# An opening written out per engine: folds amid the first front and scan, weight sums from a streamed reading, weights rounded on ScalarE

## The chip, the cores and the metric

One NeuronCore of a Trainium2 chip runs the whole kernel. The metric is device time in microseconds of one launch. All times below are microseconds from the start of the profiled span unless marked ns.

## What is computed

A pre-norm decoder layer on x of shape [4, 512, 512]: a linear-attention block with data-dependent mixing and a decaying state, a cross-attention block over a context of 64 rows with 16 latent heads, and a feed-forward block whose three weight matrices are made ternary.

```python
x = x + rec_attn(layernorm(x))       # mixes x with its shifted self, state S = S * decay + k v, out r S, group norm, gate, Wo
x = x + cross_attn(layernorm(x), ctx_512)   # q_big = x Wq w_kc_q; scores; softmax; ctx_lat = attn kv w_kc_kv; Wo
x = x + ffn(layernorm(x))

def weight_quant(w):
    scale = 1.0 / jnp.clip(jnp.mean(jnp.abs(w)), EPS)
    wq = jnp.clip(jnp.round(w * scale), -1.0, 1.0) / scale
# ffn: gate = aq(x) wq(w_gate), up = aq(x) wq(w_up); h = silu(gate) * up; out = aq(fwht(h)) wq(w_down)
```

The mean of |w| runs over a whole matrix of 2048 x 512 numbers, so no number of a matrix can be rounded before all of it has been read.

## The kernel before, in words

The kernel is written for the engines by hand: each engine (PE, ACT = ScalarE, DVE = VectorE, POOL = GpSimd, and SP, which only issues transfers) has its own program, and semaphores join them. x is cut into 8 chunks, 2 of 256 rows for each of the 4 batches. A chunk passes three stages: the **front** (norm, transpose, the mixing `mus`, `blend` and `add_x`, the projections w, k, v, r, g), the **scan** with what hangs on it (8 units of state recurrence, group norm, gate, output projection `f_out`), and the **back** (cross-attention and feed-forward). The function `steps` overlaps them: `turn(scan, back, ahead)` works on the scan of one chunk, the back of the chunk before and the front of the chunk after at once. The first two turns are the **opening**: `turn(None, None, (0, 0))` and `turn((0, 0), None, (0, 1))`. Six turns in a hardware loop and two closing ones follow, and none of those is touched by the change.

Two one-time jobs lie in the opening. The **folds**: for each of 8 pairs of heads, `fold(pair)` on PE multiplies the cross-attention weights with each other and with the rotated context, through one of two 1792 KB ring buffers that SP loads (`pairs`, L342). ACT copies intermediate results, DVE copies four "v" tiles into `vst` (L1233) and four "g" tiles into `gst` (L1240), and SP writes them to DRAM scratch in `ship(pair)`: four v transfers of 256 KB (L338), whose DRAM side is 2 x 64 rows of 2 KB, and one g transfer of 1 MB (L345). Pairs 0 to 3 lie in the first front, 4 to 7 amid the scan of chunk 0 (`quantize_now`). The **weights**: for each of the 3 matrices SP loads 4 MB into `wraw` in three parts (L331), ACT sums magnitudes in 8 steps (`magnitudes`, L916), PE totals them (`weight_total`, L494), and DVE makes three passes over each part (`quantize`, L1280, L1282, L1284) into the bf16 tile `wf`. `wf` also holds the ring buffers and `vst`, so it can't be overwritten while these are alive. Part c of the next matrix may only be loaded when part c of the present one is rounded, so the three matrices go one after another, and the front of chunk 1 stands around them.

Each scan unit u needs values repeated over the partitions: `repeat_values` (L370) on SP issues four 128 KB transfers per unit, POOL multiplies them by k (L1741), DVE runs the recurrence (`f_states`, L1395) and multiplies by r (`f_outputs`, L1411), PE reduces (`f_reduce`, L591). Unit u may only be repeated when unit u - 3 has been scanned (`scanned`).

SP issues its transfers strictly in program order on one queue. A wait in SP's program holds back every transfer behind it.

Of the kernel before, what the change touches and what calls it, by code (L numbers as in the profile page):

```python
# [56 lines left out]
def psum_jobs():  # L57
# [27 lines left out]
    return [("pair", NPAIR // 2, around(4, pair)), ("weight", 3, around(4, weight)), ("front", NCH, front),  # L85
# [4 lines left out]
def decoder_layer(nc, x, ctx_t, ctx_roll, pack, pairs, ffn, out):  # L90
    COL, PACK_W = packing()
    ctx = ExitStack()
    with ctx:
# [93 lines left out]
        wraw = area(BK, 8192)  # L187
        thirds = [(4352, 8192), (0, 2176), (2176, 4352)]
        mags = area(BK + 8192, 1024)
        S0 = BK + thirds[0][0]  # L190
# [35 lines left out]
        asum = st[:, 176:184]  # L226
# [46 lines left out]
        def read_out(phase, step, *name):  # L273
# [4 lines left out]
        names = ["const_in", "pack_in", "pack2_in", "ctx_in", "ring0_in", "ring1_in", "g_out0", "g_out1", "v_out0", "v_out1", "raw_in",  # L278
                 "x_in0", "x_in1", "g_in0", "g_in1", "v_in0", "v_in1", "y_out0", "y_out1",
                 "zeroed", "quant", "kv1_done", "kv_done", "prep", "asum_done", "wm_done", "wq_done", "gn2_done", "wv_sum", "wv_mean", "wv_centred",  # L280
# [9 lines left out]
        def steps(eng, turn):  # L290

            turn(None, None, (0, 0))
            turn((0, 0), None, (0, 1))
# [11 lines left out]
        def _(sp):  # L308
# [17 lines left out]
            def load_matrix(m, parts):  # L326
                for c in parts:
                    lo, hi = thirds[c]
                    if m > 0:
                        sp.wait_ge(s["wq_done"], 3 * m - 2 + c)  # L330
                    sp.dma_start(wraw[:, lo:hi], ffn[m, :, lo:hi]).then_inc(s["raw_in"], 16)  # L331


            def ship(pair):
                q, u = pair // 2, pair % 2
                for a in range(4):
                    sp.wait_ge(*read_out("pair", q, f"v{a // 2}{a % 2}", u))
                    sp.dma_start(vd[2 * (a % 2):2 * (a % 2) + 2, 64 * (a // 2):64 * (a // 2) + 64, pair, :],  # L338
                                 vst[u][:, a, :]).then_inc(s[f"v_out{u}"], 16)
                sp.wait_ge(*read_out("pair", q, "g3", u))  # L340
                if pair + 2 < NPAIR:
                    sp.dma_start(ring[u], pairs[pair + 2]).then_inc(s[f"ring{u}_in"], 16)  # L342
                if pair == NPAIR - 1:
                    load_matrix(0, range(0, 1))
# [7 lines left out]
            def repeat_values(n, units, after=None):  # L352
                for u in units:
                    m, vg = u // 4, u % 4
                    if u == 0:

                        if after is not None:
                            sp.wait_ge(*after)
# [20 lines left out]
            def turn(scan, back, ahead):  # L379
# [3 lines left out]
                quantize_now = scan and not back  # L383
                if scan:
                    repeat_values(n, range(4, 6))
                if quantize_now:
                    load_x(*ahead)
                    ship(4)
# [41 lines left out]
        def _(pe):  # L430
# [309 lines left out]
            def turn(scan, back, ahead):  # L740
# [17 lines left out]
                if quantize_now:  # L758
                    fold(4)
# [1150 lines left out]
```

## Time and profile before

| | us |
|---|---|
| median of 3 runs | 1461.55 (1456.05 to 1462.44) |
| the profiled execution, device time | 1456.8 |
| its span | 1455.0 |
| span up to the end of the opening on DVE | 385.7 |

The profiled execution lies 4.75 below the median; of its 1456.8, 1.8 lie outside the span. The opening ends where DVE starts unit 2 of the second scan. In a view by stretch, "DMA share" is the mean busy share of the core's 16 DMA engines, so that one busy engine is 1/16 = 0.0625. In the timeline of SP, "SPq" rows are the issuing of transfers; where the queue is full, issuing itself takes long.

### The profile page before, as it was taken

How to read it: one execution, taken by the hardware profiler on the slowest of the kernel's cores; microseconds unless marked ns; L12 is line 12 of the kernel's file. 1: busy time of each engine (PE TensorE's matmuls, PEld its weight loads, DVE VectorE, ACT ScalarE, POOL GpSimd, SP SyncE). 2: the span in 40 equal slices, each digit the busy share in tenths (PEclk: the TensorE clock that was granted, in tenths of full speed). 3: DMA queues.
4: the chain of work that ended last, by engine and by line, in shares of the span. 5: the costliest groups of instructions: out<-in, count | busy, mean ns of one | idle time of the engine just before them, and what ended most of it. 6: DMA issues, size and time to landing. Idle time of an engine off the chain costs nothing.

```text
span 1455.0 us, 15352 instructions
## 1 busy us (share of the span) xinstructions
PE 1149.8 (79%) x4982; PEld 696.1 (48%) x4982; DVE 909.4 (63%) x1432; ACT 550.4 (38%) x1240; POOL 320.1 (22%) x200
## 2 busy tenths in 40 slices
PE   6972856147588998898989998989899899878665
PEld 3551423035244754574457445744674466435343
DVE  3520843066977686677667857775778677765353
ACT  3110112334143634364436344435444354454442
POOL 1111210012422142215212512151224214301000
PEclk9986886679799999999899999989999999999787
DMA  7444353335221052005200510141024103220000
GB/s 295 153 159 152 102 185 139 110 115 205 89 89 37 16 159 88 1 27 162 74 1 30 174 58 0 46 160 58 1 78 126 58 4 99 87 87 29 15 1 15
DMA packets 63609, 126.77 MB, mean 87 GB/s; under 512 B 5408, under 2 KB 38432, under 8 KB 59040
## 3 DMA queue, kind: packets, MB, share of 16 engines
q1 hardware_dynamic: 61504, 110.98, 22.4%
q10 hardware_dynamic: 2016, 14.68, 3.0%
q8 instruction: 46, 0.75, 0.2%
q14 instruction: 43, 0.35, 0.1%
HBM read 71.12 MB, written 20.97 MB: 63 GB/s over the span
## 4 chain that ended last, share of the span: by engine, by line
PE 38%; DVE 21%; issue 14%; DMA 8%; ACT 7%; POOL 7%; SPq 6%; DVEq 0%; POOLq 0%; ACTq 0%
PE bank L435 17%; PE bank L662 7%; POOL work L1741 4%; DVE work L1395 4%; PE bank L708 3%; DMA wf<-in_pairs 3%; DVE work L1518 3%; DMA work<-work 3%; SPq L338 3%; DVE work L1517 2%; ACT work L916 2%; PE bank L591 2%; DVE work L1350 2%; SPq L370 2%; PE bank L531 2%
## 5 line engine op out<-in xcount | busy, mean ns | idle before, releaser
L435 PE MATMUL bank<-work,wp 128*128 128x256 f32 (+2 forms) x1024 | 247.6, 397 | 32.4 <-DVE work L1350 17.9
L435 PEld LDWEIGHTS bank<-work,wp 128*128 128x128 f32 (+2 forms) x1024 | 188.7, 189 | 86.2 <-issue 45.1
L1395 DVE TENSOR_TENSOR_SCAN work<-bank,work 128x256 f32<-128x256 f32 x256 | 171.3, 733 | 82.0 <-POOL work L1741 77.2
L1741 POOL TENSOR_TENSOR work<-work 128x1024 f32<-128x1024 f32 x64 | 153.2, 2397 | 256.9 <-DMA work<-work 256.9
L435 PE MATMUL bank<-wf,work 128*128 128x512 bf16 (+1 forms) x800 | 195.5, 398 | 11.8 <-issue 4.5
L1732 POOL TENSOR_TENSOR work<-work 128x512 f32<-128x512 f32 x64 | 75.4, 1200 | 400.4 <-DVE work L1350 400.4
L435 PEld LDWEIGHTS bank<-wf,work 128*128 128x128 bf16 (+1 forms) x800 | 81.1, 105 | 119.0 <-issue 22.8
L591 PE MATMUL bank<-work,wp 128*64 128x256 f32 x512 | 77.1, 430 | 58.3 <-DVE work L1366 53.3
L662 PE MATMUL bank<-gv,work 128*128 128x512 f32 x256 | 118.5, 612 | 0.0
L435 PE MATMUL bank<-gv,work 128*128 128x512 f32 x256 | 117.6, 603 | 0.8 <-ACT work L1013 0.6
L1022 ACT ACTIVATE work<-bank,st 128x64 f32<-128x64 f32 x256 | 76.2, 328 | 96.7 <-DVE st L1453 96.7
L1524 DVE TENSOR_REDUCE st<-work 128x1 f32<-128x2048 f32 x16 | 36.6, 2286 | 80.3 <-ACT work L1072 80.3
L591 PEld LDWEIGHTS bank<-work,wp 128*64 128x64 f32 x512 | 34.3, 149 | 108.0 <-issue 56.7
L1518 DVE TENSOR_TENSOR work<-work 128x1024 f32<-128x1024 f32 x64 | 84.9, 1326 | 0.0
L708 PE MATMUL bank<-wp,work 128*128 128x128 f32 x512 | 73.4, 294 | 13.8 <-ACT work L1066 13.8
L1517 DVE TENSOR_TENSOR work<-work 128x1024 f32<-128x1024 f32 x64 | 82.8, 1294 | 1.3
L435 PE MATMUL bank<-wp,work 128*128 128x512 f32 x128 | 64.4, 660 | 23.6 <-POOL work L1755 23.6
L531 PE MATMUL bank<-zx,wp 128*128 128x256 f32 x320 | 76.6, 388 | 7.7 <-ACT zx L945 4.0
L1411 DVE TENSOR_TENSOR work<-work,bank 128x1024 f32<-128x1024 f32 x64 | 78.0, 1218 | 1.6
L662 PEld LDWEIGHTS bank<-gv,work 128*128 128x128 f32 x256 | 49.3, 198 | 57.8 <-issue 57.4
L708 PEld LDWEIGHTS bank<-wp,work 128*128 128x128 f32 x512 | 66.6, 203 | 19.3 <-ACT work L1066 15.6
L1503 DVE TENSOR_TENSOR work<-work,bank 128x512 f32<-128x512 f32 x64 | 41.7, 681 | 52.9 <-ACT work L1057 41.3
(139 smaller groups left out, 1594.4 us busy)
## 6 DMA issues: line engine op xcount, KB each, us to landing
work<-work SPq DMA_DIRECT2D x256, 128.0 KB, 2.4
gv<-g_scratch SPq DMA_DIRECT2D x16, 1024.0 KB, 7.6
wf<-in_pairs SPq DMA_DIRECT2D x8, 1792.0 KB, 17.6
gv<-v_scratch ACTq DMA_DIRECT2D x14, 1024.0 KB, 5.2
v_scratch<-wf SPq DMA_DIRECT2D x32, 256.0 KB
g_scratch<-gv SPq DMA_DIRECT2D x8, 1024.0 KB, 16.5
work<-in_ffn SPq DMA_DIRECT2D x6, 1088.0 KB, 5.0
work<-in_ffn SPq DMA_DIRECT2D x3, 1920.0 KB, 7.0
```

Of the source, the lines that this page charges most:

```text
L435: last = mm(dst, l, r, start=(n == 0), stop=(n == len(pairs_) - 1), **kw)
L531: last = mm(ps[:, C * a:C * a + C], wx2[:, k // 4, (2 * j + a) * P:(2 * j + a) * P + P], zx[:, k, :], start=True, stop=True)
L591: last = mm(ps[64 * i:64 * i + 64, C * (vg // 2):C * (vg // 2) + C], selw[:, 64 * j:64 * j + 64], state[u % 2][:, 2 * i + r, 0:C], start=( ...
L662: last = mm(job.bank[:], cross(n).aT[i][:, h, :], gv[:, h // 4, h % 4, :], start=(h == 0), stop=(h == 7))
L708: last = mm(ps[:, a * P:a * P + P], hT[:, j % 2, a * P:a * P + P], had, start=True, stop=True)
L1022: last = f(cross(n).et[i][:, XL * head:XL * head + XL], job.bank[:, XL * h:XL * h + XL], ACT.Exp, bias=mx[:, q, h:h + 1], accum_out=sm[:, ...
L1395: last = v.tensor_tensor_scan(S[:, vv, 1:C + 1], decay.bank[:, C * m:C * m + C], vrep(n, u)[:, vv, :], S[:, vv, 0:1], ALU.mult, ALU.add)
L1411: v.tensor_tensor(S[:, :, 0:C], S[:, :, 0:C], r.bank[:, C * m:C * m + C].unsqueeze(1).to_broadcast([P, 4, C]), ALU.mult).then_inc(s["rs_re ...
L1517: v.tensor_tensor(dst[:, :, 0, :], src[:, :, 0, :], src[:, :, 1, :], ALU.add)
L1518: v.tensor_tensor(dst[:, :, 1, :], src[:, :, 0, :], src[:, :, 1, :], ALU.subtract).then_inc(s["bfly"], 1)
L1732: g.tensor_tensor(a, a, xT[:, 2 * j:2 * j + 2, 1:C + 1], ALU.add).then_inc(s["mixed"], 1)
L1741: g.tensor_tensor(kv, kv, kT[:, m, :].unsqueeze(1).to_broadcast([P, 4, C]), ALU.mult).then_inc(s["kv_ready"], 1)
```

## The change

The opening becomes a function `opening()` of its own for each engine; `turn` loses its branches `fold_now` and `quantize_now`. All other turns are as before.

- **Folds.** `fold` on PE is cut in two, `fold_in` (up to the qt product) and `fold_out` (the v and g products), and on DVE in `fold_v` and `fold_g`. Pairs 0 to 2 lie in the first front, 3 to 7 amid the scan; `fold_v(7)` and `fold_g(7)` come on DVE behind `f_scaled(0)`. The ring is refilled when `qt` is done (`refill`), no longer when the copies are done, and `repeat_values` for chunk 0 is written between the ships.
- **Sums.** `magnitudes` no longer reads `wraw`. ACT itself issues 24 loads of 1024 columns (512 KB each) into three stage buffers, three ahead, and sums each in place, from the first front to pair 7. One PE product and one DVE step give all three scales.
- **Rounding.** The matrices are read a second time, in 12 pieces of 2048 columns (1 MB) with four buffers; piece 0 is issued ahead of `ship_v(7)`. ACT multiplies and adds the magic number (`round_weights`), DVE does two passes, of which the second reads and writes bf16. Piece j >= 4 waits for DVE's first pass on piece j - 3. SP issues the repeats of units 0 to 3 of chunk 1 behind all 12 pieces.

```diff
-            def load_matrix(m, parts):
...
+            def load_piece(j):
+                if j == 0:
+                    sp.wait_ge(s["asum_done"], NMAG)
+                elif j == 1:
+                    sp.wait_ge(*filled("pair", NPAIR // 2 - 1, "g3", 1))
+                elif j == 3:
+                    sp.wait_ge(s["scanned"], 7)
+                elif j >= 4:
+                    sp.wait_ge(s["wlow"], j - 3)
+                c = PIECE * (j % 4)
+                sp.dma_start(raw[j % 4], ffn[j // 4, :, c:c + PIECE]).then_inc(s[f"raw_in{j % 4}"], 16)
+
+            def refill(pair):
+                q, u = pair // 2, pair % 2
+                sp.wait_ge(*filled("pair", q, "qt", u))
+                sp.dma_start(ring[u], pairs[pair + 2]).then_inc(s[f"ring{u}_in"], 16)
...
+            def load_stage(j):
+                c = MAG * (j % 8)
+                nc.scalar.dma_start(stage[j % 3], ffn[j // 8, :, c:c + MAG]).then_inc(s[f"stage_in{j % 3}"], 16)
+
+            def magnitudes(parts):
+                for j in parts:
+                    act.wait_ge(s[f"stage_in{j % 3}"], 16 * (j // 3) + 16)
+                    f(stage[j % 3], stage[j % 3], ACT.Abs, accum_out=asum[:, j:j + 1]).then_inc(s["asum_done"], 1)
+                    if j + 3 < NMAG:
+                        act.wait_ge(s["asum_done"], j + 1)
+                        load_stage(j + 3)
+
+            def round_weights(parts):
+                for j in parts:
+                    if j == 0:
+                        act.wait_ge(s["wr_done"], 1)
+                    act.wait_ge(s[f"raw_in{j % 4}"], 16 * (j // 4) + 16)
+                    f(raw[j % 4], raw[j % 4], ACT.Identity, bias=magic, scale=wrs[:, j // 4:j // 4 + 1]).then_inc(s["wround"], 1)
...
-                    v.tensor_scalar(a, a, wrs[:, m:m + 1], MAGIC, ALU.mult, ALU.add).then_inc(s["quant"], 1)
...
-                    v.tensor_scalar(a, a, MAGIC + 1.0, MAGIC - 1.0, ALU.min, ALU.max).then_inc(s["quant"], 1)
...
-                    v.tensor_scalar(wf[:, m, lo:hi], a, -MAGIC, None, ALU.add).then_inc(s["wq_done"], 1)
...
+                    v.tensor_scalar(q, raw[j % 4], -MAGIC, 1.0, ALU.add, ALU.min).then_inc(s["wlow"], 1)
+                    ve.wait_ge(s["wlow"], j + 1)
+                    v.tensor_scalar(q, q, -1.0, None, ALU.max).then_inc(s["wq_done"], 1)
```

On SP, from the end of the initial loads to the middle of the scan of chunk 0, the program before reads (`v_scratch<-wf` is a ship of v, `g_scratch<-gv` of g, `wf<-in_pairs` a ring load, `work<-work` the repeats, `work<-in_ffn` the weights):

```order
L338 DMA v_scratch<-wf 2x64x512 x4
L342 DMA wf<-in_pairs 128x3584
L345 DMA g_scratch<-gv 128x4x512
L370 DMA work<-work 128x1x256 x24
L312 DMA xin<-in_x 128x2x512
L338 DMA v_scratch<-wf 2x64x512 x4
L342 DMA wf<-in_pairs 128x3584
L345 DMA g_scratch<-gv 128x4x512
L370 DMA work<-work 128x1x256 x8
```

and in the change, from the ship of pair 1:

```order
L345 DMA v_scratch<-wf 2x64x512 x4
L351 DMA g_scratch<-gv 128x4x512
L339 DMA wf<-in_pairs 128x3584
L373 DMA work<-work 128x1x256 x12
L345 DMA v_scratch<-wf 2x64x512 x4
L351 DMA g_scratch<-gv 128x4x512
L339 DMA wf<-in_pairs 128x3584
L373 DMA work<-work 128x1x256 x4
L345 DMA v_scratch<-wf 2x64x512 x4
L373 DMA work<-work 128x1x256 x4
```

What moved: before, four ships stand ahead of the first repeat and then 24 repeat transfers (units 0 to 5) stand together; now two ships stand ahead of it, and each later unit has one ship of v ahead of it.

On ACT, from the norm of chunk 1 to the loop, before (L916 sums magnitudes, L945 is the tanh of z, L952 that of w, L961 copies k and v, L975 the decay, L988 the gate):

```order
L916 ACTIVATE work,st<-work 128x1024 x8
L937 ACTIVATE work<-bank 128x2x256 x2
L945 ACT_TABLE_LOAD
L945 ACTIVATE zx<-bank 32x256 x5
L916 ACTIVATE work,st<-work 128x1024 x8
L952 ACTIVATE wt<-bank 64x256
L961 ACTIVATE work<-bank 128x512
...
L975 ACTIVATE bank<-work 128x512
L916 ACTIVATE work,st<-work 128x1024 x8
L988 ACTIVATE work<-bank 128x512 x2
```

and in the change (L982 rounds a piece, L1002, L1010, L1017, L1026, L1040 and L1053 are the old L937, L945, L952, L961, L975 and L988):

```order
L982 ACTIVATE work<-work,wp,st 128x2048
L1002 ACTIVATE work<-bank 128x2x256 x2
L982 ACTIVATE work<-work,wp,st 128x2048 x2
L1010 ACT_TABLE_LOAD
L1010 ACTIVATE zx<-bank 32x256 x5
L982 ACTIVATE work<-work,wp,st 128x2048 x2
...
L982 ACTIVATE work<-work,wp,st 128x2048 x3
L1026 ACTIVATE work<-bank 128x512 x2
L1040 ACTIVATE bank<-work 128x512
L982 ACTIVATE work<-work,wp,st 128x2048 x4
L1053 ACTIVATE work<-bank 128x512 x2
```

What moved: the 24 sums are gone from here, and 12 roundings stand in their place, each of which waits for the transfer of its piece.

## Rows read from the trace of the kernel before

**Rows 1.** The page: span and the 40 slices of it.

```profile
span 1455.0 us, 15352 instructions
DMA  7444353335221052005200510141024103220000
```

**Rows 2.** Stretches: busy us per engine, granted clock, DMA share, GB/s.

```profile
0.00:385.70 385.70, 223.59 (x766) 139.33 (x766) 179.85 (x270) 83.99 (x161) 62.62 (x45) 0.81 0.43 156
385.70:1455.00 1069.30, 926.25 (x4216) 556.82 (x4216) 729.60 (x1163) 466.38 (x1080) 257.47 (x156) 0.94 0.19 62
53.00:65.00 12.00, 12.00 (x40) 6.36 (x39) 4.95 (x8) 2.88 (x7) 0.00 (x0) 1.00 0.13 51
396.00:402.00 6.00, 6.00 (x21) 2.56 (x20) 5.86 (x10) 3.77 (x27) 3.01 (x2) 1.00 0.88 286
```

**Rows 3.** Timeline of SP: start us, us, what it issues.

```profile
41.42 21.84 SPq L338 DMA_DIRECT2D v_scratch<-wf  x4
63.31 4.97 SPq L342 DMA_DIRECT2D wf<-in_pairs  x1
68.89 21.23 SPq L338 DMA_DIRECT2D v_scratch<-wf  x4
```

**Rows 4.** DMA issues up to 386: KB each, us from issue to landing.

```profile
wf<-in_pairs SPq DMA_DIRECT2D x8, 1792.0 KB, 17.6
work<-work SPq DMA_DIRECT2D x52, 128.0 KB, 2.5
wp<-in_pack SPq DMA_DIRECT2D x1, 3584.0 KB, 24.6
```

**Rows 5.** Waits up to 386: us in total, times, longest.

```profile
POOL work L1741 <- DMA work<-work: 99.4, 8, 32.2
PE bank L494 <- ACT work L916: 41.2, 3, 27.6
ACT work L916 <- DMA work<-in_ffn: 31.9, 2, 26.8
```

**Rows 6.** Timeline of DVE: start us, us, line, operation, what ended its wait.

```profile
142.88 2.67 DVE L1395 TENSOR_TENSOR_SCAN work<-bank,work 128x256 f32<-128x256 f32 x4 [33.76 <-POOL work L1741]
152.54 0.15 DVE L1415 TENSOR_REDUCE carry<-work 128x4 f32<-128x4 f32 x1
203.74 2.68 DVE L1395 TENSOR_TENSOR_SCAN work<-bank,work 128x256 f32<-128x256 f32 x4
242.50 1.75 DVE L1434 RECIPROCAL work<-work 128x256 f32<-128x256 f32 x1 [0.22 <-ACT work L999]
326.54 2.16 DVE L1284 TENSOR_SCALAR wf<-work 128x3840 bf16<-128x3840 f32 x1
361.83 4.18 DVE L1284 TENSOR_SCALAR wf<-work 128x3840 bf16<-128x3840 f32 x1
385.70 0.15 DVE L1391 TENSOR_REDUCE work<-carry 128x4 f32<-128x4 f32 x1
```

**Rows 7.** Timeline of PE: reduction, variance, output projection, transpose, low rank.

```profile
212.09 1.95 PE L591 MATMUL bank<-work,wp 128*64 128x256 f32 x16
238.87 1.89 PE L435 MATMUL bank<-work,wp 128*128 128x256 f32 x8
250.51 9.24 PE L435 MATMUL bank<-wp,work 128*128 128x512 f32 x16 [9.75 <-POOL work L1755]
259.58 1.03 PE L508 MATMUL bank<-wp,work 128*128 128x128 f32 x8
298.53 5.76 PE L435 MATMUL bank<-work,wp 128*128 128x256 f32 x16 [9.71 <-DVE work L1323]
```

**Rows 8.** Groups of one shape: count, busy us, mean ns of one.

```profile
L1087 ACT ACTIVATE work<-work,wp,st 128x2048 f32<-128x2048 f32 x16 | 33.5, 2092 | 24.8 <-DVE st L1527 24.8
L1534 DVE TENSOR_SCALAR work<-work 128x2048 bf16<-128x2048 f32 x16 | 19.6, 1222 | 8.5 <-ACT work L1087 8.5
L1741 POOL TENSOR_TENSOR work<-work 128x1024 f32<-128x1024 f32 x64 | 153.2, 2397 | 256.9 <-DMA work<-work 256.9
```

More of the change, by code:

```diff
@@ L186, in decoder_layer @@
         gst = [gv[:, u, :, :] for u in range(2)]
[L187 to L190, printed above, removed]
+        NPIECE, PIECE = 12, 2048
+        raw = [area(BK + PIECE * i, PIECE) for i in (1, 2, 3, 0)]
+        NMAG, MAG = 24, 1024
+        stage = [area(BK + MAG * (1 + i), MAG) for i in range(3)]
+        S0 = BK + 4352
         krd = [area(S0 + 512 * u, 512).rearrange("p (b n) -> p b n", b=B) for u in range(2)]
@@ L339, in ship, with ship_g @@
                                  vst[u][:, a, :]).then_inc(s[f"v_out{u}"], 16)
+            def ship_g(pair):
+                q, u = pair // 2, pair % 2
                 sp.wait_ge(*read_out("pair", q, "g3", u))
[L341 to L344, printed above, removed]
                 sp.dma_start(gd[:, pair, :, :].rearrange("b p n -> p b n"), gst[u]).then_inc(s[f"g_out{u}"], 16)
@@ L412, in turn @@
                         load_v(n, scan[0], half)
-                if not scan and not back:
-                    for pair in range(4):
-                        ship(pair)
                 if ahead:
-                    repeat_values(number(ahead), range(0, 4), (s["asum_done"], 24) if quantize_now else None)
+                    repeat_values(number(ahead), range(0, 4))
                 if back:
@@ L741, in turn @@
                 n, k, p = number(scan), number(back), number(ahead)
-                fold_now, quantize_now = not scan and not back, scan and not back
                 cross_now = scan and back
@@ L794, in turn @@
                     f_out(n)
-                if fold_now:
-                    fold(0)
                 if back:
@@ L876, in _ @@
             pe.wait_ge(s["kv_done"], 1)
-            steps(pe, turn)
+            steps(pe, opening, turn)
         @block.scalar
@@ L1097, in turn @@
                 n, k, p = number(scan), number(back), number(ahead)
-                fold_now, quantize_now = not scan and not back, scan and not back
                 cross_now = scan and back
@@ L1544, in turn @@
                 n, k, p = number(scan), number(back), number(ahead)
-                fold_now, quantize_now = not scan and not back, scan and not back
                 cross_now = scan and back
@@ L1713, in _ @@
+            steps(ve, opening, turn)
         @block.gpsimd
@@ L1791, in turn, with opening @@
                     f_products(p, range(0, 1))
-            steps(gp, turn)
+            def opening():
+                f_delta(0)
+                for path in ("w", "v", "r", "g"):
+                    add_x(0, path)
+                f_products(0, range(0, 6))
+                f_bonus(0, 0)
+                f_products(0, range(6, 8))
+                f_bonus(0, 1)
+                f_gated(0)
+                f_delta(1)
+                for path in ("w", "v", "r", "g"):
+                    add_x(1, path)
+                f_products(1, range(0, 1))
+            steps(gp, opening, turn)
 SCORES = [(0, 0), (1, 0), (0, 1), (1, 1)]
```

417 lines of the change are left out of this document (263 added, 154 removed).

## The prediction, made before the change was run

> **What bounds the kernel now.** I read the stretches first. The part up to the end of the opening takes 385.7 of 1455.0 and everything behind it 1069.3 [rows 1, 2]. The change touches the first part alone, so the forecast is a new length for 385.7. In it the engines are mostly idle (PE 224, DVE 180, ACT 84 busy of 386) while the transfers move 156 GB/s, against 62 later. So I looked for waits and then for transfers.
>
> The waits [rows 5] say: POOL waits 99.4 in all for the repeated values, PE 41.2 for the magnitude sums, ACT 31.9 for the raw weights. The first scan starts at 142.88, after DVE idled 33.8 for POOL [rows 6]. So repeats that land late hold the first scan, and the one-at-a-time reading of the matrices holds the second front.
>
> Why the repeats land late is in SP's timeline [rows 3]. Four ships of v take 21.84 and 21.23 merely to be issued, a ring load 4.97, and the ships of two neighbouring pairs start 68.89 - 41.42 = 27.47 apart. The queue is full. But the 16 transfer engines are not: in a stretch in which nothing but ships of v is under way the DMA share is 0.13 and the rate 51 GB/s [rows 2]. 0.13 of 16 is two engines, with 25.5 GB/s each. A 256 KB ship of v thus takes 262144 B / 51 GB/s = 5.14, four of them 20.6, on two engines that I call the **hot pair**. Every other transfer is spread over 16 and costs the hot pair its sixteenth: at 25.5 GB/s per engine a ring load of 1792 KB 4.5 (I take 4.4), a ship of g 2.6, four repeats 1.3 (I take 1.45). 20.6 + 4.4 + 2.6 = 27.6, and 27.47 was read. So the folds before run at the pace of the hot pair, and each transfer lands only when the hot pair has reached it: ring loads 17.6 after issue [rows 4], the first repeats 12.3 after the last was issued [rows 8], though repeats with a free queue take 2.5.
>
> **The change, part by part.**
>
> *Removed.* The three stops of the second front for raw weights and sums, 31.9 + 41.2 of waits [rows 5], and one of three DVE passes. From the transpose of chunk 1 (259.58) to the end of the opening (385.70) lie 126.1 [rows 6, 7]. *Moved.* Repeats 0 to 2 stand behind two ships of v instead of four; ring loads are issued earlier. *Added.* 24 loads of 512 KB that ACT issues: 1.25 each on the hot pair, 30 in all. The ships of v stay as they are, 8 x 20.6 = 165. So I follow the hot pair.
>
> *Start of the scan.* The initial loads end at 4.1 + 24.6 = 28.7 (SP issues the last of them, its eighth transfer, at 4.1; landing [rows 4]). Behind them, up to the repeats of unit 0: three ring loads 13.2, x of chunk 1 1.3, two ships of v 41.2, two of g 5.2, one unit 1.45, ten stage loads 12.5 (stages 0 to 9 are asked for by about 90, since ACT waits for little in the front): 103.6, against 140.4 before (128.08 + 12.30 [rows 8]). The copies and waits on PE and DVE all lie earlier than this: the values of v are ready at about 80. Product 2.4 [rows 8], both first scan units with bonus and gates 9.8 (142.88 to 152.69 [rows 6]), first copy of pair 2 at 116.4. Here is a gap: repeats 1 and 2 are through at 106.5, and the next ship of v can't be issued before 116.4. Four ships land 23.7 after the issue (20.6 and 3 of start): 140.2.
>
> *Up to unit 7.* Now the hot pair never rests, since the copies of a pair are made one scan unit before their turn: four ships of v 82.4, four of g 10.4, three ring loads 13.2, repeats 3 to 7 7.3, stages 10 to 23 17.5. Sum 130.8, so the repeats of unit 7 land at 271. Before, unit 7 was scanned at 203.74 [rows 6]; this step loses 70.
>
> *From there to the second front.* Product, scan, multiply 6.3; reduction 2, sum 0.7, square 0.6, variance 1.9, root 0.8 (the two PE terms: [rows 7]), the rest is a DVE or ACT instruction of under 0.8 each: 284.2. From the root to the gated output 8.0 (242.50 to 250.51 [rows 6, 7]). Behind `f_scaled` (290) DVE copies pair 7, and PE's g products wait bank by bank for it until 294; then the output projection, 8 (9.24 at a reduced clock before [rows 7]), and the transpose, 1: 303. Before this point was 260.6. The folds of pairs 6 and 7, which held DVE and PE between the scan and this point before, are gone from it, all but 2 of them.
>
> *The second front.* Pair 7 is shipped from 290.6: its v lands at 314.3, its g at 316.9, raw pieces 1, 2, 3 every 2.5 behind it (319.4, 322, 324.5), then 2 MB of g for the cross-attention, then piece 4 at 332. ACT has `round_weights(1, 2)` ahead of the tanh of z. z is ready at 317 (303 + total, scales and rounding of piece 0 4.5, transposed copy, difference and mix 3.5, low rank 5.8 [rows 7]), its tanh comes at 324 to 327: 7 lost to the ship of pair 7. A rounding is taken as 2.09, DVE's first pass as 1.22, both [rows 8]. For the pass from bf16 to bf16 there is no row: bounds 0.3 (a quarter of 1.22) and 1.22, I take 0.7, between them, for half the bytes. A piece then costs DVE 2.0. Then: mixing for w and k 5.6, pieces 2 and 3 4.0, mix v and statistics 3: 340.3; norm, tanh of w and decay, all waiting on ACT for this 5.3: 345.6; pieces 5 to 7 on ACT 6.3, beside v on PE, then its copies: 354.3. The repeats follow piece 11 and land at 360.7, product 2.4 to 3, scan at 363.7. To the end of the opening: two scan units with four pieces between them, 9.8 + 8.0 = 17.8, so **381.6, against 385.7: 4 less.** The second front is 47 shorter than before, and begins 42 later. In the profiled execution's terms that is 1456.8 - 4 = 1453; against the median of 1461.55 it is 1457.5. What a measurement of this kernel can tell from no change is 0.5%, 7.3 us; 4 is less.
>
> What holds whether ACT's loads really cost the hot pair: no row before has ACT's loads beside ships of v. The nearest is a stretch with a 1 MB load from ACT beside repeats from SP, with share 0.88 and 286 GB/s [rows 2]; two queues shared the 16 engines there and did not add up to more. The bounds are 0 and 1.25 per load; I take 1.25, by that row. The Trainium skill says the same in "DMA: Bandwidth & Descriptors", Rules for kernel authors: spreading transfers over issuing engines doesn't raise bandwidth, since all of them run on the same 16. By that rule the 24 loads cost 30 here; without it the streaming would be free. The next case is that one.
>
> **Rivals.**
>
> *Free streaming (faster).* If a hot engine fits 512 KB loads in between ships of v at no cost, the repeats of unit 0 land 12.5 earlier and those of unit 7 17.5 more, and all behind it moves with them: 381.6 - 30 = 352, 34 less than before: **1428**. For it: only two of 16 engines are hot. Against it: they show a busy share that fills exactly two engines.
>
> *Small terms at their low ends (faster).* The output projection at full clock 7.2 (-1), DVE's last pass 0.3 (-3), no waiting of the mix for POOL (-2), the gap of the hot pair 3 shorter: -9, so 13 less than before: **1449**.
>
> *DVE against POOL (slower).* The same DVE pass took 2.16 at 326.54 and 4.18 at 361.83, when POOL worked [rows 6]. The last four pieces and pieces 5 to 7 now lie where POOL adds and multiplies; I counted no collision. Each costs 2.0. Up to five leave the result within 0.5%; from the sixth on it is slower than before by over 0.5%; with eight, +16 - 4 = +12: **1473**. The Trainium skill, in "SBUF — State Buffer", Who interferes with whom, has the two engines share one pair of ports as an exclusive lock that the loser waits for in full. By that rule a pass that meets a product could wait up to 2.4, which gives the same case with +15. It decides at the same number of collisions.
>
> *The change does what its words say.* If folds and sums were hidden altogether, the scan would run at DVE's pace and the opening would fall below 330. The ships of v alone, 165 on two engines, plus 28.7 and the other transfers, speak against it; I count it with the first rival.
>
> **How the numbers follow.** Forecast, within 0.5%: 0.40. Free streaming 0.10, low ends 0.22, so faster by over 0.5%: 0.32. Collisions or other waits of ACT's program order, slower: 0.28. The range reaches from between the two faster cases, 1439, to the case of eight collisions, 1474; it leaves out the 0.10 and a tail above.
>
> **What would show it.** In the profile after: 51 GB/s at share 0.13 again, in most of 120 to 290 with the stage loads on top; ships of successive pairs 34 apart in the scan; the first scan at 106, the scan of unit 7 at 274, the transpose of chunk 1 at 302, the end of the opening at 382, the rest 1069. A first scan unit at 94 or ships 28 apart would show free streaming. DVE passes above 1.3 on the weights would show the collisions. The forecast is wrong if the hot pair is not hot in the change, or if an engine between two units takes over 34, so that it, not the hot pair, sets the pace.

## The result: the opening is 6.6 us longer, the kernel slower by 0.7%

The changed kernel takes 1470.13 us (median of 6 runs, 1466.65 to 1472.61), the kernel before 1460.8 beside it (6 runs, 1455.32 to 1465.69). The ratio is 1.0067, with a 95% interval of 1.0043 to 1.0092. So it is slower. The median lies above the 0.5% below which the prediction would tell no difference, the low end of the interval just under it. Forecast was 1457.5. The profiled execution took 1470.08, of which 1468.0 is span.

| us | before | forecast | after |
|---|---|---|---|
| first scan of chunk 0 starts | 142.88 | 106 | 106.43 |
| its unit 7 starts | 203.74 | 274 | 274.23 |
| transpose of chunk 1 starts | 259.58 | 302 | 304.02 |
| first scan of chunk 1 starts | 366.2 | 363.7 | 371.08 |
| end of the opening | 385.70 | 381.6 | 392.35 |
| everything behind it | 1069.3 | 1069 | 1075.65 |

The page of after: its span, its transfers in 40 slices, and one group (busy us, mean ns of one | idle before it, what ended it). To compare with [rows 1] and the last line of [rows 8]: POOL's product now idles 346.4 for repeats, 256.9 before.

```profile
span 1468.0 us, 15366 instructions
DMA  9364552265231042005100510151024103220000
...
L1873 POOL TENSOR_TENSOR work<-work 128x1024 f32<-128x1024 f32 x64 | 151.3, 2367 | 346.4 <-DMA work<-work 346.3
```

Stretches of after, columns as in [rows 2]:

```profile
0.00:392.35 392.35, 229.80 (x762) 140.09 (x762) 158.11 (x262) 107.29 (x173) 60.66 (x45) 0.78 0.52 186
392.35:1468.00 1075.65, 929.32 (x4216) 558.73 (x4216) 730.04 (x1163) 466.58 (x1080) 257.57 (x156) 0.94 0.19 62
121.90:126.00 4.10, 4.10 (x26) 2.75 (x25) 3.46 (x7) 1.24 (x3) 0.00 (x0) 1.00 0.13 51
```

DVE has lost 21.7 us of work in the opening and ACT gained 23.3, as the diff says, and the opening is still longer. The third line is the sign of the hot pair (the two busy DMA engines of the prediction) that [rows 2] showed: 51 GB/s at a share of 0.13. Cut in steps of 2 us, the share lies at 0.12 or above in every step from 119 to 274, and at 0.12 to 0.14 with 46 to 57 GB/s in about two fifths of them. So the pair hardly rests in the scan, as the prediction had it, while the other 14 engines often do.

SP's timeline of after, for [rows 3]: the ships of v of pairs 2 to 6.

```profile
116.87 9.80 SPq L345 DMA_DIRECT2D v_scratch<-wf  x4
...
141.72 23.16 SPq L345 DMA_DIRECT2D v_scratch<-wf  x4
...
175.62 23.73 SPq L345 DMA_DIRECT2D v_scratch<-wf  x4
...
213.21 18.57 SPq L345 DMA_DIRECT2D v_scratch<-wf  x4
...
239.91 16.25 SPq L345 DMA_DIRECT2D v_scratch<-wf  x4
```

From pair 3 on they start 33.9, 37.6 and 26.7 apart, 32.7 on the average, where neighbours in the first front of before were 27.5 apart. Merely to issue four ships takes up to 23.7, since the queue is full of what waits for the pair. The transfers up to 392, for [rows 4], and the waits, for [rows 5]:

```profile
work<-in_ffn ACTq DMA_DIRECT2D x24, 512.0 KB, 7.2
...
work<-work SPq DMA_DIRECT2D x52, 128.0 KB, 4.2
```

```profile
POOL work L1873 <- DMA work<-work: 185.3, 9, 46.3
PE bank L554 <- ACT zx L1010: 9.1, 1, 9.1
PE bank L583 <- ACT wt L1017: 5.3, 1, 5.3
ACT work L982 <- DMA work<-in_ffn: 15.6, 3, 12.0
DVE wf L1378 <- ACT work L982: 17.8, 3, 10.0
```

The stops for sums, 41.2 on PE and 31.9 on ACT, are gone. POOL's wait for repeats has grown from 99.4 to 185.3. Behind it stands a group of new, small waits: PE and DVE for ACT, ACT for pieces. These small ones lie in the second front. DVE's timeline of after, for [rows 6]: the two scans of chunk 0, the passes over pieces 1, 5, 8 and 9, the first blend, the scan of chunk 1, the end of the opening.

```profile
106.43 2.68 DVE L1491 TENSOR_TENSOR_SCAN work<-bank,work 128x256 f32<-128x256 f32 x4 [19.55 <-POOL work L1873]
...
274.23 1.39 DVE L1491 TENSOR_TENSOR_SCAN work<-bank,work 128x256 f32<-128x256 f32 x2 [20.61 <-POOL work L1873]
...
323.04 1.23 DVE L1378 TENSOR_SCALAR wf<-work 128x2048 bf16<-128x2048 f32 x1 [10.01 <-ACT work L982]
324.30 0.69 DVE L1380 TENSOR_SCALAR wf<-wf 128x2048 bf16<-128x2048 bf16 x1
330.99 0.69 DVE L1446 TENSOR_TENSOR work<-bank,work 128x512 f32<-128x512 f32 x1 [6.00 <-PE bank L554]
...
351.93 1.23 DVE L1378 TENSOR_SCALAR wf<-work 128x2048 bf16<-128x2048 f32 x1 [5.62 <-ACT work L982]
...
371.08 2.68 DVE L1491 TENSOR_TENSOR_SCAN work<-bank,work 128x256 f32<-128x256 f32 x4 [7.21 <-POOL work L1873]
...
376.82 2.72 DVE L1380 TENSOR_SCALAR wf<-wf 128x2048 bf16<-128x2048 bf16 x1
379.46 3.36 DVE L1378 TENSOR_SCALAR wf<-work 128x2048 bf16<-128x2048 f32 x1
...
392.35 0.15 DVE L1487 TENSOR_REDUCE work<-carry 128x4 f32<-128x4 f32 x1
```

ACT there: the rounding of piece 1 ahead of z's tanh, and the norm of chunk 0, which waits for DVE and has w's tanh behind it.

```profile
320.91 2.09 ACT L982 ACTIVATE work<-work,wp,st 128x2048 f32<-128x2048 f32 x1 [11.98 <-DMA work<-in_ffn]
...
326.91 1.92 ACT L1010 ACTIVATE zx<-bank 32x256 f32<-32x256 f32 x5
...
343.71 1.52 ACT L992 ACTIVATE work<-xs,st 128x512 f32<-128x512 f32 x2 [5.22 <-DVE st L1404]
...
346.54 0.38 ACT L1017 ACTIVATE wt<-bank 64x256 f32<-64x256 f32 x1
```

And PE, for [rows 7]: the transpose of chunk 1 (it ends at 305.06), the 24 products of the first mix, the product of w's tanh, and 8 products of the mix behind it.

```profile
304.02 1.04 PE L531 MATMUL bank<-wp,work 128*128 128x128 f32 x8
...
328.88 7.27 PE L554 MATMUL bank<-zx,wp 128*128 128x256 f32 x24 [9.12 <-ACT zx L1010]
...
346.96 2.08 PE L583 MATMUL bank<-wt,wp 128*128 128x256 f32 x4 [5.29 <-ACT wt L1017]
348.83 3.62 PE L554 MATMUL bank<-zx,wp 128*128 128x256 f32 x8
```

The granted clock of PE was 0.74 from 328.88 to 336.08 and 0.50, its lower level (1.2 GHz), from 346.96 to 352.2. Ahead of the first PE had idled 9.12, ahead of the second 5.29.

### The profile page after: what moved, and what is told of

It is laid out like the page before. It is cut to its first block, busy times and chain, and to the rows that moved or that the text cites. A ratio compares the mean times of both kernels' runs of the same rounds, so it can differ in the third digit from the quotient of the medians.

```text
span 1468.0 us, 15366 instructions
## 1 busy us (share of the span) xinstructions
PE 1159.1 (79%) x4978; PEld 698.8 (48%) x4978; DVE 888.2 (61%) x1423; ACT 573.9 (39%) x1252; POOL 318.2 (22%) x200
## 4 chain that ended last, share of the span: by engine, by line
PE 38%; DVE 21%; issue 15%; DMA 7%; POOL 7%; SPq 6%; ACT 5%; DVEq 0%; POOLq 0%; ACTq 0%
PE bank L457 18%; PE bank L685 6%; DMA work<-work 6%; POOL work L1873 5%; DVE work L1491 4%; PE bank L731 3%; SPq L373 3%; DVE work L1614 3%; DVE work L1613 2%; PE bank L554 2%; PE bank L614 2%; DVE work L1446 2%; PE bank L510 2%; PE bank L672 1%; PE bank L722 1%
## 5 line engine op out<-in xcount | busy, mean ns | idle before, releaser
L1873 POOL TENSOR_TENSOR work<-work 128x1024 f32<-128x1024 f32 x64 | 151.3, 2367 | 346.4 <-DMA work<-work 346.3
L457 PEld LDWEIGHTS bank<-wf,work 128*128 128x128 bf16 (+1 forms) x800 | 81.0, 104 | 119.4 <-issue 23.7
L1087 ACT ACTIVATE work<-bank,st 128x64 f32<-128x64 f32 x256 | 76.2, 328 | 97.5 <-DVE st L1549 97.5
L510 PE MATMUL bank<-work 128*128 128x512 f32 x64 | 39.5, 775 | 68.1 <-DVE wf L1331 68.1
L554 PE MATMUL bank<-zx,wp 128*128 128x256 f32 x320 | 78.3, 395 | 11.2 <-ACT zx L1010 9.1
L1446 DVE TENSOR_TENSOR work<-bank,work 128x512 f32<-128x512 f32 x80 | 52.6, 684 | 42.7 <-PE bank L554 38.6
```

Source lines behind the costliest of these rows:

```text
L457: last = mm(dst, l, r, start=(n == 0), stop=(n == len(pairs_) - 1), **kw)
L554: last = mm(ps[:, C * a:C * a + C], wx2[:, k // 4, (2 * j + a) * P:(2 * j + a) * P + P], zx[:, k, :], start=True, stop=True)
L1446: v.tensor_tensor(mix[i % 2][:, 2 * j:2 * j + 2, :], ps[:].rearrange("p (a t) -> p a t", a=2), delta[:, 2 * j:2 * j + 2, 1:C + 1], ALU.mul ...
L1873: g.tensor_tensor(kv, kv, kT[:, m, :].unsqueeze(1).to_broadcast([P, 4, C]), ALU.mult).then_inc(s["kv_ready"], 1)
```

## Experiments

The theory after the result had three parts. (A) Up to the second front two DMA engines set the pace, in both kernels, and the streamed reading makes them slower. (B) The second front is long because weight work stands in the engines' program orders. (C) The 6.35 behind the opening isn't from the change. The rivals were that PE and DVE set the pace of the scan, that the second front's matmuls at the lower clock are its bound, and that the changed opening slows the loop. "Edge" below is the start of DVE's copy of `xlast` for chunk 1 (297.95 in after), a mark just ahead of the transpose. "Edge to end" runs from it to the end of the opening, so that it leaves out differences that arose earlier.

### The orders of the second front

**e1.** The repeats of unit 0 ahead of piece 11.

```diff
-                for j in range(4, NPIECE):
+                for j in range(4, NPIECE - 1):
                     load_piece(j)
-                repeat_values(1, range(0, 4))
+                repeat_values(1, range(0, 1))
+                load_piece(NPIECE - 1)
+                repeat_values(1, range(1, 4))
```

> Edit: the changed kernel, with the repeats of unit 0 of chunk 1 issued ahead of piece 11 instead of behind it. In the changed kernel piece 11 is issued at 358.99 us and lands at 366.45, and the repeats behind it land at 368.14, though their values are in SBUF from 360.4. Theory (the late repeats are one of the things that stretched the second front): they land by 361 to 364, the second scan of chunk 1's first unit starts at 364 to 367 instead of 371.08, and the opening ends 4 to 6 us earlier, at 386 to 388; the run is near 1465. Rival (the weights are the bound, and piece 11 then comes later and holds the last two roundings): the scan starts earlier, but the opening still ends within 1.5 us of 392.35. Rival 2 (something else held the repeats): no earlier scan.

Measured: one run, 1465.0. The opening ends at 385.9. The edge came 1.3 later than in after, so edge to end is 86.7 against 94.4. The scan starts at 368.27, 4 earlier relative to the edge, and from there to the end it takes 17.7 us where after took 21.3. DVE's timeline shows why:

```profile
368.27 2.67 DVE L1493 TENSOR_TENSOR_SCAN work<-bank,work 128x256 f32<-128x256 f32 x4 [3.75 <-POOL work L1875]
...
374.12 0.69 DVE L1382 TENSOR_SCALAR wf<-wf 128x2048 bf16<-128x2048 bf16 x1
374.73 1.22 DVE L1380 TENSOR_SCALAR wf<-work 128x2048 bf16<-128x2048 f32 x1
```

These are the two passes that took 2.72 and 3.36 in after, beside POOL's products (POOL's L1873 from 376.24 on). Here POOL's next product runs from 370.65 to 373.01, ahead of them. So the edit gave two things, an earlier scan (4.1) and 3.6 behind its start, where the two passes no longer collide with POOL's product.

**e2.** ACT's tanh of z ahead of the roundings.

```diff
                 f_turned(1)
-                round_weights(range(1, 3))
                 f_tanh(1)
-                round_weights(range(3, 5))
+                round_weights(range(1, 5))
...
                 f_xz(1, 0, 1)
-                quantize(range(1, 2))
                 blend(1, "w")
+                quantize(range(1, 2))
```

> Edit: the changed kernel, with ACT's tanh of the low rank of chunk 1 ahead of the roundings of pieces 1 and 2, and DVE's passes on piece 1 behind blend w. In the changed kernel that tanh has its input at 319.8 us and starts at 326.9, since ACT waits 11.98 us for piece 1 and rounds two pieces first. Theory (the program order on ACT put the late pieces' transfers on the front's path): the tanh starts near 320, the first blend near 324 instead of 330.99, and the opening ends 2 to 6 us earlier (part of the 7 us is lost again where ACT waits for piece 5 and for the norm of the other chunk). Rival (the front's later steps wait for the weights' transfers anyway): the blends are earlier, the end of the opening stays within 1.5 us of 392.35.

Measured: one run, 1469.34; edge at 296.8, scan of chunk 1 at 365.0, end 386.3, edge to end 89.5. The end is 6.1 earlier, edge to end 4.9 shorter. Part of a 7 us lead is lost, as expected: PE still waits 9.84 for w's tanh, which stands behind the norm of chunk 0. The time of the whole run hardly moved, since everything behind the opening took 1081.1 in this profile (see C).

**e3.** No pieces 4 to 11.

```diff
                 for j in range(4, NPIECE):
-                    load_piece(j)
...
+                for m in range(1, 3):
+                    sp.dma_start(wf[:, m, :], wf[:, 0, :]).then_inc(s["wq_done"], 16)
```

> Edit: the changed kernel without pieces 4 to 11: they are not loaded, not rounded on ACT and not cut on DVE; matrices 1 and 2 are copied from matrix 0 by two transfers at the end of the opening, so the output is not that of the reference. It measures what the weights' second and third matrix cost the second front (16 passes on DVE of 0.69 to 3.36 us, 22.0 us by the rows from 343.59 on and 1.91 before, 8 roundings on ACT of 2.1). Theory (the weights beside the front are what made the second front 88.3 us instead of the forecast 78.6): the opening ends 14 to 22 us earlier, at 370 to 378. Rival (the front's own chain, matmuls at the lower granted clock and the waits between DVE, PE and ACT, is the bound, and the weights fill its gaps): the opening ends at 384 or later.

Measured: the opening ends at 376.7, 15.7 earlier (edge to end 80.1): inside the range of theory B, so the weight work fills no mere gaps. But of the 14.3 that edge to end lost, 11.2 lie behind the start of the scan, where the passes over four pieces and their collision are gone. Ahead of the scan pieces 4 to 11 cost only 3.1. Its whole, 1472.72, says nothing: the two copies added at the end hold up the first turn of the loop, 63.4 us long instead of 45.2.

**e12.** Both orders together, and the norm of chunk 0 early, where DVE waits for ACT anyway. The transfers of v are as they were.

```diff
                 f_turned(1)
+                deviation(0, sk, "b", 2, 0)
+                normalised(0, sk, "b", 2, 0, xs[:, 0, :, :], cross(0).xn)
                 f_tanh(1)
-                round_weights(range(1, 5))
-                deviation(0, sk, "b", 2, 0)
-                normalised(0, sk, "b", 2, 0, xs[:, 0, :, :], cross(0).xn)
+                round_weights(range(1, 4))
```

> Edit: the changed kernel with all three orders (repeats of unit 0 ahead of piece 11, ACT's tanh ahead of the roundings with DVE's piece 1 behind blend w, the norm of chunk 0 early), the transfers of v as they are. Alone, the first brought the end of the opening from 392.35 us to 385.9 and the second to 386.3; forecast was 381.6. Theory (the second front was long by its program order alone, some 10.7 us over the forecast): the gains largely add, the opening ends at 376 to 382, chunk 1's first transpose stays near 304, and the run is level with the kernel before or up to 8 us faster, 1453 to 1463. Rival (the two orders gain the same microseconds, and the pieces' transfers, from the third one's issue on, are the bound): the opening ends at 384 to 387, and the run is within 4 us of 1463. Either way the loop behind it is 1069 to 1081 us.

Measured: 1458.82 (12 runs) beside 1462.34 before (17 runs), ratio 0.9967 (0.9947 to 0.9987). The opening ends at 379.45, 12.9 earlier than after's, with the transpose at 304.90, and below the forecast 381.6. Nothing was taken out of the kernel for this: same work, same bytes. The whole gain lies ahead of the scan: from the edge to the scan's start it takes 59.1, where after took 73.1, and behind it 21.5 against 21.3. Of these 14.0, e1's earlier scan (4.1) and e2's order (4.9) account for 9.0 if they add. The other 5.0 came with the early norm, which was never tried alone. PE's timeline shows part of the gain:

```profile
321.29 5.45 PE L556 MATMUL bank<-zx,wp 128*128 128x256 f32 x24 [2.01 <-ACT zx L1012]
...
333.77 1.10 PE L585 MATMUL bank<-wt,wp 128*128 128x256 f32 x4 [0.57 <-DVE work L1447]
334.71 1.89 PE L556 MATMUL bank<-zx,wp 128*128 128x256 f32 x8
```

These are the groups that took 7.27, 2.08 and 3.62 in after. Here PE waited 2.01 and 0.57 ahead of them instead of 9.12 and 5.29, and its granted clock was 1.00 in each: 4.5 less in all. e2 has one of each: its mix, behind a wait of 2.00, took 5.45, and its product of w's tanh, behind one of 9.84, took 2.07. So the 1.8 of the mix are in e2's share already. DVE's timeline, with the collision back in its old place (so that e1's 3.6 is not among the gains):

```profile
357.96 2.68 DVE L1492 TENSOR_TENSOR_SCAN work<-bank,work 128x256 f32<-128x256 f32 x4 [6.92 <-POOL work L1874]
...
363.93 2.72 DVE L1381 TENSOR_SCALAR wf<-wf 128x2048 bf16<-128x2048 bf16 x1
366.57 3.36 DVE L1379 TENSOR_SCALAR wf<-work 128x2048 bf16<-128x2048 f32 x1
...
379.45 0.15 DVE L1488 TENSOR_REDUCE work<-carry 128x4 f32<-128x4 f32 x1
```

### The hot pair

**e4.** The stream at a sixteenth of its bytes.

```diff
-                nc.scalar.dma_start(stage[j % 3], ffn[j // 8, :, c:c + MAG])
+                w = MAG if j < 3 else 64
+                nc.scalar.dma_start(stage[j % 3][:, 0:w], ffn[j // 8, :, c:c + w])
```

> Edit: the changed kernel, its streamed first reading cut from 512 KB to 32 KB a transfer from the fourth transfer on (128 x 64 instead of 128 x 1024), ACT's passes unchanged, so the sums of the weights are wrong and the output is not that of the reference. It takes 21 x 480 KB = 10 MB from the DMA engines during the first front and scan. The transfers of v to DRAM go over two DMA engines at 51 GB/s, and what is queued behind them on these two waits. Theory of the prediction (each streamed transfer puts 1/16 of itself on the two hot engines, 1.25 us each, 26 us over the opening): chunk 1's first transpose comes 15 to 28 us earlier than 304.04. Rival (the 32 transfers of v, 5.14 us each, set the pace alone, and the stream only fills): it comes within 8 us of 304.

Measured: one run, 1446.14. First scan at 97.5, unit 7 at 249.5, and the transpose:

```profile
279.84 1.04 PE L531 MATMUL bank<-wp,work 128*128 128x128 f32 x8
```

24.2 earlier. 480 KB less per load, a sixteenth of it per engine, at 25.5 GB/s are 1.2 us, 25.3 for 21 loads. The price per load that the prediction took fits, where the pair is hot.

**e5 and e6.** The split of the transfers of v, in the changed kernel and in the kernel before (the waits on `v_out` count double).

```diff
-                    sp.dma_start(vd[2 * (a % 2):2 * (a % 2) + 2, 64 * (a // 2):64 * (a // 2) + 64, pair, :],
-                                 vst[u][:, a, :]).then_inc(s[f"v_out{u}"], 16)
+                    for r in range(2):
+                        sp.dma_start(vd[2 * (a % 2) + r, 64 * (a // 2):64 * (a // 2) + 64, pair, :],
+                                     vst[u][64 * r:64 * r + 64, a, :]).then_inc(s[f"v_out{u}"], 16)
```

> Edit: in the changed kernel every transfer of v to DRAM (2 x 64 x 512 elements, on two DMA engines) is issued as two of 64 x 512, one for each row of the batch; its count on the semaphore doubles. Same bytes, 32 more issues. Theory (the two hot engines, 32 x 5.14 = 165 us, are what the whole first front and scan of the opening stand behind): the mean share of the two engines falls to that of the others, the first scan starts before 95 us instead of 106.43, the spacing of the v transfers falls from 25 to 38 us to under 22, and the opening ends 50 to 90 us earlier than 392.35, at 300 to 340: 1380 to 1420 in all. Rival (PE at its lower clock and the DVE, 180 and 106 us busy by 304 us, hold the same pace): the opening ends no more than 20 us earlier, the run is 1450 or more.

> Edit: the same split of the transfers of v, in the kernel before. Theory: the kernel before stands behind the same two engines (its POOL waits 99.4 us for repeats in the opening), so that it gains too, but less to nothing of the share that the order of its folds takes: the opening ends 40 to 80 us earlier than 385.70, the run is 1385 to 1425. If the changed order is worth what its author could hope, e5 is then 10 us or more faster than this one; if the stream and the roundings beside the front cost what they hide, the two are within 8 us. Rival (the hot engines are not the bound of the kernel before, since its first scan waits for folds and not for transfers): less than 15 us.

Measured: the changed kernel 1367.77, ratio to the kernel before 0.9356 (0.934 to 0.9373), the kernel before with the same edit 1366.44, ratio 0.9345 (0.9329 to 0.936); before was 1463.08. Their openings end at 289.4 and 292.3. Both gained more than forecast, 103.0 and 93.4 us. e5's stretches, issue groups of SP and transfers:

```profile
0.00:289.40 289.40, 218.34 (x761) 134.26 (x762) 158.45 (x262) 106.56 (x173) 61.21 (x45) 0.89 0.71 252
...
86.80:180.00 93.20, 78.29 (x263) 40.63 (x263) 57.02 (x95) 30.77 (x65) 17.74 (x9) 0.91 0.85 300
```

```profile
148.30 4.99 SPq L346 DMA_DIRECT2D v_scratch<-wf  x8
```

and the stretch of e6, whose bytes are fewer because it reads the matrices once:

```profile
0.00:292.30 292.30, 213.31 (x766) 132.76 (x766) 180.03 (x270) 83.65 (x161) 62.83 (x45) 0.89 0.62 206
```

Eight issues now take 5 to 7 us where four took 10 to 24, and from 86.8 to 180 PE is busy 84% of the time. The rival that PE and DVE held the pace of the kernel with the hot pair falls: by it no more than 20 were to be had. What remains of the change when the pair is cold: its opening is 2.9 shorter in the two profiles, which is less than e5, e7 and e8 below differ among each other ahead of any edit, and its time can't be told apart.

**e9.** Split and narrow stream together.

> Edit: the split of v together with the narrow stream of the run e4 (32 KB a transfer from the fourth on; the sums of the weights are wrong, the output is not that of the reference). With the hot engines in place the narrow stream brought the end of the opening from 392.35 to 367.5 us. Theory (the stream's price was its share on the two hot engines): here, where nothing is hot, it brings less than 8 us against the split alone (289.4 us). Rival (the stream costs by its bytes, 10 MB at the 290 to 300 GB/s of this stretch, 34 us): the opening ends 15 to 30 us earlier, at 260 to 275.

Measured: one run, 1355.26; the opening ends at 276.8, 12.6 before e5's. That lies between the two expectations (under 8, and 15 to 30). The same 10 MB cost 24.9 at the end of the opening where the pair is hot (e4) and 12.6 where it is cold, in a stretch where the 16 engines are busy at 0.85. The 12.6 is the difference of two single profiles and rough: the edges of e5, e7 and e8, whose code is the same up to there, lie at 205.5, 210.2 and 203.8. Why the stream still costs this much was not tried.

**e7 and e8.** The split with e1's and e2's orders, and with the early norm as well.

> Edit: the split of v together with both orders tried singly (the repeats of unit 0 ahead of piece 11; ACT's tanh of the low rank ahead of the roundings, DVE's piece 1 behind blend w). With the split alone the opening ended at 289.4 us, the tanh waited 4.76 us for PE and not for a piece, and the repeats of unit 0 were issued behind piece 11 as before. Theory: the tanh's order gives nothing here, since its input comes last from PE; the repeats give what they gave alone, so the opening ends 3 to 7 us earlier, at 282 to 286, and the run is 1360 to 1365. Rival (with the hot engines gone, the DMA engines let the repeats through in any order): under 1.5 us.

> Edit: the kernel of the run before, with the norm of chunk 0 for its cross attention (DVE's moments and scale, ACT's square root and two passes) moved ahead of the low rank of chunk 1, where DVE waits for ACT, and piece 4's rounding behind the decay. In the split kernel ACT waits 5.2 us at 236 to 241 for that norm with w1's tanh behind it, loads two tables for it, and PE waits 5.3 us for the tanh. Theory (ACT's program order holds the decay and all behind it): the decay's tanh starts 5 to 9 us earlier than in the run before, piece 5 is rounded earlier, and the opening ends 4 to 8 us earlier still, near 277 to 281; the run is 1354 to 1360. Rival (from there on the pieces' transfers, 40 us for eight from 216.8 on, are the bound): under 2 us.

Measured: 1365.29, ratio 0.9335 (0.9307 to 0.9364), and 1363.39, ratio 0.9331 (0.9306 to 0.9356), beside 1460.16. The openings end at 290.1 and 285.8, both later than expected (282 to 286, 277 to 281). Edge to end: 83.9 in e5, 79.9 in e7, 82.0 in e8. So e7 gained 4.0 there, 3.3 of it from the scan to the end, for want of the collision (18.0 against 21.3), and it ended no earlier because its edge came 4.7 later than e5's, a spread from before the edit's place. In e8 w's tanh comes at 236.90, 27.0 behind the transpose of 209.88; in e7 at 251.33, 35.1 behind that of 216.25. Of these 8 us the scan kept 1.5: the repeats, issued at 252.26, stood behind piece 10 and POOL had them only for a scan at 264.26. And e8 has the collision again: 21.5 from the scan to the end. So in edge to end the early norm gained nothing over e7 here. The times of the four split kernels can't be told apart; the least edit among them is e6's.

### The loop behind the opening

> The kernel before, unedited, for a second look at what lies behind its opening: 1069.3 us in the profile of before, 1072.3 in the same loop behind the split. The six profiles with the changed opening had 1074.1 to 1081.1 (one of them, with copies at the end of its opening, apart). If that 2 to 12 us is the run to run spread of the granted clock, this profile may show anything from 1067 to 1080; if the changed opening really costs the loop about 5 us, it shows 1068 to 1073.

> The changed kernel, unedited, for a second look at its loop (1075.7 us behind an opening of 392.35 in its first profile). If the two kernels' loops differ by their clock's chance alone, this shows anything from 1067 to 1080; if the opening costs the loop, 1074 to 1081. The opening ends within 1.5 us of 392.35 in both cases.

Measured, with the split of the span at the end of the opening; e10 first, e11 second:

```profile
0.00:386.30 386.30, 227.17 (x766) 142.59 (x766) 179.90 (x270) 83.98 (x161) 62.91 (x45) 0.78 0.44 156
386.30:1463.20 1076.90, 934.13 (x4218) 561.82 (x4216) 730.15 (x1163) 466.72 (x1080) 257.40 (x156) 0.94 0.19 62
```

```profile
0.00:392.80 392.80, 224.00 (x761) 137.18 (x762) 157.80 (x261) 107.21 (x173) 61.15 (x45) 0.80 0.52 185
392.80:1471.00 1078.20, 935.09 (x4219) 562.37 (x4217) 730.23 (x1163) 467.22 (x1080) 257.69 (x156) 0.94 0.19 62
```

The openings repeat within 0.6 us. The loop of the kernel before took 1069.3, 1072.3 (e6) and 1076.9; with the changed opening it took 1074.1 to 1081.1 in ten profiles, without e3. One turn, the same code with DVE and ACT busy for the same time, goes with the clock that PE was granted in it. Two turns of before and two of after, all for a chunk of the same kind:

```profile
431.40:571.50 140.10, 126.47 (x585) 77.57 (x584) 100.82 (x170) 62.34 (x142) 39.09 (x24) 0.96 0.21 68
994.40:1132.30 137.90, 125.59 (x585) 77.21 (x584) 100.77 (x169) 62.34 (x142) 39.15 (x24) 0.98 0.22 69
```

```profile
437.60:575.30 137.70, 125.34 (x585) 77.22 (x584) 100.89 (x169) 62.34 (x142) 39.13 (x24) 0.98 0.22 69
718.40:860.70 142.30, 128.93 (x585) 79.27 (x584) 101.09 (x170) 62.34 (x142) 39.10 (x24) 0.95 0.21 67
```

So part of the 6.35 between the first two profiles is this spread: the 1069.3 of [rows 2] is the shortest of all loops seen, and the same kernel took 7.6 more in e10. How much of it is spread stays open. The means are 1072.8 of three and 1077.5 of ten, 4.7 apart, and the timed runs point the same way, weakly: after is 9.3 longer than before where its opening is 6.6 longer, and e5 is 1.3 longer than e6, within the scatter, where its opening is 2.9 shorter. So theory C is not shown, and no cause for 3 to 5 us was found or tried.

## Why the prediction was wrong

The forecast opening was 4 shorter than before; the measured one is 6.6 longer. That is 10.75 over the forecast (392.35 - 381.6), and 8.7 of it arose in one stage. Step by step:

- **The hot pair, right in the main.** The first scan starts at 106.43 for 106, the ship of pair 2 at 116.87 for 116.4, unit 7 at 274.23 for 274. e4 fits the 1.25 per load, and e5 and e6 show that the pair held both kernels. The ships of successive pairs were to be 34 apart. They are 32.7 apart on the average, between 26.7 and 37.6, so that the first distance of 33.9 comes that near by chance. The number 140.4 for the last repeat of unit 0 before (128.08 + 12.30) is cited to [rows 8], where no such row stands; the first scan at 142.88 less a product of 2.4 gives 140.5. *Free streaming* is out: it wanted the first scan at 94.
- **From unit 7 to the transpose, nearly right:** the transpose starts at 304.02 for 302, 2.0 late.
- **The second front, the step that failed:** 78.6 forecast from the end of the transpose (303) to the end of the opening, 87.3 measured (305.06 to 392.35). By the prediction's own stations, the delay grew by 1.3 up to scale and shift of chunk 0's norm (340.3 forecast, 343.6 measured), 1.0 up to the decay (345.6, 349.9), 1.8 up to the copies of v (354.3, 360.4), 1.3 up to the landing of the repeats (360.7, 368.1) and 3.35 from the scan to the end (17.8, 21.3). It is a sum of small terms, each priced as if its engine had no neighbours and PE its full clock.
- **Which terms were too small.** The first three stations hold PE's products at the lower granted clock, 0.74 and 0.50: 1.8, 1.0 and 1.7 over the same groups at 1.00 in e12, which is about what the three grew by (4.1). The last is the two collided passes. The 1.3 of the repeats lies in their wait behind piece 11, issued at 358.99 and landed at 366.45; e1, which moves the repeats of unit 0 ahead of it, starts the scan 4.1 earlier.
- **The order of the waits, seen but taken as given.** The prediction knew that ACT's tanh was 7 late behind the roundings, that the decay waited for the norm, and that the repeats followed piece 11, and had them in its 381.6. They don't explain the excess by themselves, but they can be avoided: with these three orders changed (e12) the opening ended 12.9 earlier. PE's lower clock came behind waits of this kind, and was gone with them.
- **DVE against POOL.** The rival's mechanism is there. Six of the 24 passes over the weights took more than 1.3, the prediction's sign for it: 2.72 and 3.36, 4.2 over the price alone, and 1.41, 1.47, 1.74 and 1.47, 2.8 over. The first two of these four lie ahead of a wait for ACT that hid them. The other two, 1.3 over, lie ahead of the pass that releases piece 11, and may be the 1.3 that the repeats lost behind it; that was not tried. So the collisions are 7.0 in all and not the 16 of eight passes, of which 3.35 to 4.7 reached the end. Without them the opening would still have ended near 388, behind the 385.7 of before. By the Trainium skill, "SBUF — State Buffer", Who interferes with whom, the loser waits for the shared ports in full; the passes of 2.72 for 0.69 and 3.36 for 1.22 are 2.0 and 2.1 over, and POOL's product beside them 2.75 for 2.35: the trace agrees with a wait of about a product's length.
- **bf16 to bf16, right:** 0.69 for 0.7, which was a guess between two bounds.
- **"Everything behind it: 1069", mis-sized.** It took 1069 to 1077 in three profiles of the old opening and 1074 to 1081 in ten of the new one, with the same code. A difference of 4 us was forecast for a kernel whose loop alone moves by more. Of the 12.6 between the forecast 1457.5 and the measured 1470.13, 10.75 are the opening's.
- **The chances.** 0.28 stood on *slower*, by "collisions or other waits of ACT's program order". The outcome is that one, and the cause is only in part what it names: the collisions are 3.35 to 4.7 of the 10.75, and PE's lower clock, which it doesn't name, is about as much.

## What to carry to other kernels

Look at how many DMA engines a transfer uses before looking at its bytes. Here a low mean share with a full queue was two hot engines, with everything queued behind them waiting. Splitting their transfers was worth 6.6%, the whole rewriting of the opening with its best orders (e12) 0.3%. When one-time work is laid beside a chain, put on each engine the chain's step first and the filler behind it, transfers included, and price the steps of the chain by rows that had the same neighbours and the same granted clock. Read the length of a stretch that the change doesn't touch from more than one profile before trusting a forecast of a few microseconds.

## What the runs showed that was not expected

- The size of the hot pair's hold. 32 transfers of 256 KB, 8 MB in all, on two engines held the opening back by 93 to 103 us, and 32 issues more cost nothing visible. The Trainium skill, "DMA: Bandwidth & Descriptors", Why a DMA increments its semaphore by 16 and not by 1, says that the slowest dimension of the two access patterns decides how many engines a transfer gets; the 2 x 64 x 512 form with 51 GB/s at a share of 0.13, and its 64 x 512 halves without that stretch, agree.
- The granted clock of the opening rose from 0.78 to 0.89 with the pair cold: PE was busy 218 of 289 us instead of 230 of 392.
- Taking 10 MB out of the stream gained 12.6 us even where it met no hot engine (e9). The stretch with the stream in it ran at 300 GB/s and a share of 0.85 (e5).
